# One expert phase of 23 blocks in place of two of 17 and 13, in an attention and mixture-of-experts kernel

**Trace summary.** The page is one execution under the profiler, slowest core; times in us unless marked ns, Lnnn a source line. Parts: engine busy times, 40 slices in busy tenths (PEclk is TensorE's granted clock), DMA queues, the critical chain, the costliest instruction groups (busy, mean ns, idle before and its releaser), DMA issues.

```text
span 203.6 us, 5684 instructions
## 1 busy us (share of the span) xinstructions
PE 176.2 (87%) x2087; PEld 131.6 (65%) x2088; DVE 139.7 (69%) x459; ACT 121.8 (60%) x234; POOL 66.3 (33%) x104
## 2 busy tenths in 40 slices
PE   6779799899999899999989979988989899999400
PEld 2558666665777668667666755764779778888300
DVE  2879686787886996987888399589576676433200
ACT  2354956746677587486667738537773867777100
POOL 7540110023100105012210301313127667777771
PEclk9999999999999999999999999999999999999975
DMA  6689950002300000000100100101674214931110
GB/s 186 178 330 317 361 165 0 8 3 106 108 3 3 0 5 26 29 0 3 52 3 6 52 3 0 56 0 56 181 207 141 78 66 129 299 113 51 62 43 0
DMA packets 14798, 17.46 MB, mean 86 GB/s; under 512 B 2575, under 2 KB 13103, under 8 KB 14770
## 3 DMA queue, kind: packets, MB, share of 16 engines
q1 hardware_dynamic: 11844, 10.91, 17.4%
q0 software_dynamic: 2208, 4.24, 5.9%
q10 hardware_dynamic: 720, 1.97, 2.9%
HBM read 10.72 MB, written 8.21 MB: 93 GB/s over the span
## 4 chain that ended last, share of the span: by engine, by line
PE 49%; DVE 19%; issue 9%; DMA 6%; POOL 6%; ACT 6%; POOLq 1%; ACTq 0%; SPq 0%; DVEq 0%
PE ps L432 11%; DVE nm L1122 7%; DMA ctxs<-in_ctx_dram 6%; PE two L625 5%; POOL out_dram L372 5%; PE ps L426 5%; PE ps L527 4%; PE two L516 4%; PE ps L625 3%; PE two L505 3%; PE ps L540 3%; PE two L609 2%; DVE qL L1048 2%; ACT pr L776 2%; PE ps L553 2%
## 5 line engine op out<-in xcount | busy, mean ns | idle before, releaser
L776 ACT ACTIVATE pr<-two,kpf 128x1024 f32<-128x1024 f32 x32 | 33.9, 1110 | 16.5 <-PE two L516 16.5
L1122 DVE TENSOR_REDUCE nm<-two 128x8 bf16<-128x960 f32 x32 | 35.4, 1149 | 1.0 <-PE two L484 0.8
L372 POOL DMA_INDIRECT out_dram<-ob,hb x30 | 29.4, 979 | 13.3 <-issue 6.9
L354 POOL TENSOR_TENSOR rs<-ve,mhalf 128x2 f32<-128x2 f32 x8 | 5.8, 729 | 53.9 <-DVE ve L978 53.9
L367 POOL DMA_INDIRECT rows_by_expert<-xr,slot x16 | 16.0, 1002 | 18.0 <-PE two L516 12.6
L358 POOL TENSOR_TENSOR rs<-ve,mhalf 128x2 f32<-128x2 f32 x8 | 5.7, 712 | 46.3 <-DVE ve L978 46.3
L625 PE MATMUL two<-ew,bT 128*128 x80 | 20.5, 379 | 0.0
L756 ACT ACTIVATE bT<-two 128x256 f32<-128x256 f32 x30 | 11.3, 382 | 11.3 <-PE two L609 11.0
L527 PE MATMUL ps<-pr,va 128*32 128x256 f32 x256 | 17.3, 385 | 0.6 <-ACT pr L776 0.6
L762 ACT ACTIVATE ob<-hb 128x256 f32<-128x256 f32 x30 | 17.7, 592 | 0.0
L783 ACT ACTIVATE ou<-ps 128x512 f32<-128x512 f32 x16 | 9.5, 596 | 13.1 <-PE ps L527 13.0
(11 more groups left out here) (148 smaller groups left out, 396.1 us busy)
## 6 DMA issues: line engine op xcount, KB each, us to landing
hb<-rows_by_expert SPq DMA_DIRECT2D x30, 130.0 KB, 2.7
rows_by_expert<-zer SPq DMA_DIRECT2D x2, 1040.0 KB, 8.4
xr<-in_x_dram SPq DMA_DIRECT2D x8, 256.0 KB, 4.4
ew<-in_expert_w_dram SPq DMA_DIRECT2D x2, 1024.0 KB, 8.8
ctxs<-in_ctx_dram ACTq DMA_DIRECT2D x1, 896.0 KB, 8.6
out_dram<-ob,hb POOLq DMA_INDIRECT x30, 2.4
w_nat<-in_Wk_dram ACTq DMA_DIRECT2D x1, 256.0 KB, 3.3
w_nat<-in_Wq_dram ACTq DMA_DIRECT2D x1, 256.0 KB, 4.2
```

The lines of the kernel that those rows point to most:

```text
L372: pool.indirect_dma_start(out_rows, bass.IndirectOffsetOnAxis(ap=hb[:, j % HR, C_ID:C_ID + 1].bitcast(U32), axis=0), ob[:, j % HR, :], Non ...
L776: act.activation(pr[:, 2 * g:2 * g + 2, :, :], two[g][:, :, :], ACT.Exp, scale=SCALE, bias=kpf[:, b:b + 1]).then_inc(s("a_exp"), 1)
L1122: v.tensor_reduce(nm[:, b % 2, h, :, :].rearrange("p c (r q) -> p r c q", r=NP)[:, 2 * g:2 * g + 2, :, 0:2], two[g][:, :, 0:G * S].rearran ...
```

**Old kernel.**

| | before |
|---|---|
| time, median of 3 runs (lowest, highest) | 205.37 us (205.29, 205.64) |
| the profiled execution's own time | 205.58 us |
| its span | 203.6 us |
| busy: PE, DVE, ACT, POOL | 87%, 69%, 60%, 33% |
| POOL stores of blocks (L372), 30 | 979 ns each |
| POOL scatters (L367), 16 | 1002 ns each |

**Reference program.**

```python
# x: (8, 256, 256); context: (8, 120, 256); 16 heads; 8 experts of 256 x 256
x = x + attention(layernorm(x), ctx, ctx)          # masked cross attention

def _L0_ffn_ref(x, router_w, router_b, expert_w, expert_b):
    hs = x.reshape(-1, h)                          # 2048 rows of 256
    logits = hs @ router_w + router_b
    probs = jax.nn.softmax(logits, axis=-1)
    idx = jnp.argmax(probs, axis=-1)
    gate = jnp.take_along_axis(probs, idx[:, None], axis=-1)
    expert_out = jnp.einsum('th,ehd->ted', hs, expert_w) + expert_b
    dispatch = jax.nn.one_hot(idx, expert_w.shape[0], dtype=hs.dtype) * gate
    return jnp.einsum('te,ted->td', dispatch, expert_out).reshape(b, s, h)

x = x + _L0_ffn_ref(layernorm(x), router_w, router_b, expert_w, expert_b)
```

**Patch.** All eight batches form one phase (16 row tiles, 23 blocks), so every block is worked behind the scatter of batch 7. The block steps are taken out of the places between the router steps of the last batches, on all engines; on TensorE idle matmuls (128x128 by 128x512, bf16, into a bank that nobody reads) stand in several of those places. The second buffer in DRAM, its zero fill, and its share of addresses and counts are gone; the first is larger. The core of the diff:

```diff
-    FB = (0, 5, B)
-    NSP = [(FB[p + 1] - FB[p]) * TH for p in range(2)]
+    FB = (0, B)
+    PH = len(FB) - 1
+    NSP = [(FB[p + 1] - FB[p]) * TH for p in range(PH)]
...
-            sp.dma_start(rows_d[1].rearrange("(e r) d -> r e d", e=E)[0:P], zeros).then_inc(s("d_z1"), 16)
-
...
@@ gpsimd @@
-            store_block(0)
-            store_block(1)
             scatter(B - 3)
             rsqrt2(B - 1)
-            store_block(2)
             scatter(B - 2)
-            store_block(3)
-            store_block(4)
             scatter(B - 1)
-            for j in range(5, NB):
+            for j in range(NB):
                 store_block(j)
...
@@ tensor @@
                         if i == B - 1:
-                            block_step(0)
-                            block_step(1)
                             c_logits(R)
...
             c_out_turn(B - 1)
-            block_step(2)
+            keep_warm(4)
             pe.wait_ge(s("v_on"), TH * (B - 1) + 1)
             c_hidden_turn(B - 2)
             c_norm_turn(B - 1)
-            block_step(3)
             r_ranks(B - 3)
             pe.wait_ge(s("a_hT"), B - 1)
+            keep_warm(2)
             c_project(B - 1)
-            block_step(4)
             c_logits(B - 2)
-            block_step(5)
-            block_step(6)
+            keep_warm(6)
             r_ranks(B - 2)
             c_hidden_turn(B - 1)
-            block_step(7)
+            keep_warm(2)
             c_logits(B - 1)
-            block_step(8)
-            block_step(9)
+            keep_warm(4)
             r_ranks(B - 1)
-            for j in range(10, NB + 2):
+            keep_warm(16)
+            for j in range(NB + 2):
                 block_step(j)
...
@@ scalar: block_step(0) to (8) gone from between the steps @@
             gate_exp(B - 1)
-            for j in range(9, NB + 1):
+            for j in range(NB + 1):
                 block_step(j)
...
@@ vector @@
                         if isC:
                             normalise(C)
-                        if i == B - 1:
-                            block_counts(0)
-                            block_rows(0)
-                            block_experts(0)
...
             route_logits(B - 1)
-            block_step(8)
             route_choice(B - 1)
-            block_step(9)
             slots(B - 1)
-            block_step(10)
-            block_counts(1)
-            block_step(11)
-            block_rows(1)
-            block_step(12)
-            block_step(13)
-            block_experts(1)
-            for j in range(14, NB + 2):
+            block_counts(0)
+            block_rows(0)
+            block_experts(0)
+            for j in range(2, NB + 2):
                 block_step(j)
```

More of the change, by code:

```diff
@@ L52, in xattn_moe_kernel @@
     bias_d = nc.dram_tensor("expert_bias_parts", [2, E, D], F32).ap()
-    rows_d = [nc.dram_tensor(f"rows_by_expert_{p}", [E * CAPR, CW], F32).ap() for p in range(2)]
+    rows_d = [nc.dram_tensor(f"rows_by_expert_{p}", [E * CAPR, CW], F32).ap() for p in range(PH)]
     out_rows = out.rearrange("b t d -> (b t) d")
@@ L137, in xattn_moe_kernel @@
         bef = sb("bef", [P, NBP[0]])
-        be = sb("be", [P, 2, 20], I32)
-        ra = sb("ra", [P, 2, 20], I32)
+        be = sb("be", [P, PH, NBP[0]], I32)
+        ra = sb("ra", [P, PH, NBP[0]], I32)
         hb = sb("hb", [P, HR, CW])
@@ L172, in xattn_moe_kernel @@
         NCONST = 19
-        NLATE = 12
+        NLATE = 10 + PH
         S_ = {}
@@ L180, in s @@
             return S_[name]
-        for n in ("d_w0 d_w1 d_w2 d_w3 d_e d_bqk d_mk d_kp d_bv d_bias d_z0 d_z1 d_c0 d_c1 d_sc0 d_sc1 d_ebs d_ebp "
+        for n in ("d_w0 d_w1 d_w2 d_w3 d_e d_bqk d_mk d_kp d_bv d_bias d_z0 d_c0 d_c1 d_sc0 d_ebs d_ebp "
                   "c_pool c_nm c_late c_ebp c_warm c_dve c_va v_bv a_T a_mk a_kbH a_kbL "
@@ L276, in load_block @@
                 sp.dma_start(hb[:, j % HR, :], rows_d[p][bass.ds(rows[n], P), :]).then_inc(s(f"d_hb{j % HR}"), 16)
-            for p in range(2):
+            for p in range(PH):
                 sp.wait_ge(s("v_be"), 2 * p + 1)
```

**Estimate beforehand.** The prediction took the last stretch to be bound by GpSimd's stores. Its terms, -2.6 for fewer stores, -2.1 for the freed chain and +7.5 for the round trip, sum to +2.8 us: 208.1 us, range 206.5 to 210.5.

**After the run.** Change in run time: +1.9%.

The changed kernel takes 209.77 us (median of 10 runs, 207.62 to 210.58) where the kernel before takes 205.39 us (10 runs, 205.29 to 208.74): ratio 1.0194, 95% interval 1.0158 to 1.023 (the ratios here come from the single executions and are not the quotients of the medians; here that would be 1.021). It is 4.4 us slower. The profiled execution took 209.91 us and spans 208.2 us; that of before took 205.58 us and spans 203.6 us. The two spans differ by 4.6 us, and the rest of this document accounts for those.

A forecast was written before the change was run, and what follows sets the result against it.

The forecast's parts named there:

- Only two stores fewer stand behind the last scatter, -2.6 us: GpSimd's tail: 23 stores behind the last scatter where 25 were before, at 1.28 us a store: -2.6 us.
- The freed router chain brings the last scatter forward by 2.1 us: Last batch's router chain: without interleaved blocks delaying it, the last scatter starts at about 164.5 for 166.58, -2.1 us.
- The round trip of the rows costs 8.8 us for the usual 1.3: Last scatter to first store: GpSimd idles through landing, load and first block's work, 8.8 us for 1.3: +7.5 us.
- The clock might fall and would then cost 1 to 3 us on top: TensorE ahead of the first block: idle some 4 us; if the granted clock fell here, 1 to 3 us more.
- It is faster only if the chain saves 5 us or more: Router chain up to the last scatter: saving 5 us or more instead of 2.1 gives about 204.8 us; faster 0.05.

The follow-up runs named there:

- a second version: The changed kernel with 32 idle matmuls in place of 16 ahead of the first block, the others as they are: 209.13 us, ratio 1.0108 to the kernel before.

**Why the prediction was right, and what it missed.**

The main cause: GpSimd issues both the scatters and the stores of the blocks, at 1.28 to 1.29 us each, and its line of stores sets the end. Before the change its next store came 1.27 us behind the last scatter, because blocks of the first phase were ready, and five stores had been done in gaps of the router chain. After it GpSimd waits 9.96 us for the rows of the last scatter to come back as a finished block, and all 23 stores follow. At full clock this gap costs 7.7 us more than before, while an earlier last scatter and two stores fewer behind it give back 2.7 and 2.3 us. The time went from 205.39 to 209.77 us, ratio 1.0194 (1.0158 to 1.023). The second cause is TensorE's clock, which fell to its half in two stretches of the tail. A version with enough idle matmuls to keep the clock at 1.00 parts the two. In us, from the traces:

| part of the span | before | changed | changed, full clock |
|---|---|---|---|
| start of the last scatter | 166.58 | 165.00 | 163.92 |
| from there to the next store | 1.27 | 9.96 | 8.97 |
| from there to the start of the last store | 30.70 | 28.75 | 28.41 |
| from there to the end | 5.05 | 4.49 | 4.50 |
| span | 203.6 | 208.2 | 205.8 |

At full clock the sum is -2.7 + 7.7 - 2.3 - 0.55 = +2.2 us, and the clock adds 1.1 + 1.0 + 0.3 = 2.4 us in the profiled execution. The -0.55 us behind the last store's start has no term in the prediction, and no run explains it.

Point by point:

- *Only two stores fewer stand behind the last scatter, -2.6 us.* Right: 22 steps in 28.41 us for 24 in 30.70, -2.3 us. That GpSimd's line is the limit was shown by leaving out nine of its 23 stores, every second one in the middle of the line, at full clock: from last scatter to last store 35.4 us for 37.4. TensorE, at 1.20 us a block, is close behind.
- *The freed router chain brings the last scatter forward by 2.1 us.* At full clock it was 2.7 us, in the changed kernel's own profile 1.6, since TensorE's turn of batch 7's rows and its router product ran at half clock.
- *The round trip of the rows costs 8.8 us for the usual 1.3.* The total is right at full clock: 8.97 us, and 8.90 in a second version. Two of its parts were off and nearly cancelled, which is luck. The prediction had 2.6 us for the scatter's landing, 2.7 for a load, 0.6 between them and 2.9 for the first block's work; the chain at full clock has 2.56, 2.13, 1.36 and 2.92. The time between is longer because TensorE's program turns three blocks before it multiplies the first, so that the third load is on the chain. That part is the order of the program and not the price of memory: the first block's turned copy was ready at about 169.8 us and its product began with the bias at 170.44, some 0.6 us (an estimate from these two times; no run has another order). That the round trip, in this order of the program, lies whole on the path was shown with one more load ahead of the blocks' loads: it made the gap 1.91 us longer and the last store 1.9 us later. The Trainium skill, in "Perfetto Trace Analysis", section "DMA Instruction — SWDGE (GPSIMD)", says that the end the profiler gives such an instruction is that of descriptor generation and not of the data's movement. The trace agrees: the changed kernel's last scatter shows 0.98 us busy, and the chain has its landing 2.50 us behind its start.
- *The clock might fall and would then cost 1 to 3 us on top.* It fell, and cost 2.4 us in the profiled execution, more than half of its excess of 4.6. This is the step that failed as far as the point forecast goes: the sum put it at nothing, since TensorE's idle stretch ahead of the first block, taken as some 4 us, was held to be short enough, by the tail of the kernel before, where the clock fell 5 us after the last matmul. In the changed kernel it fell at about 171 us after 2.65 us of idle time, and at about 157 us after 1.94 us amid the router chain, a place that the prediction didn't look at. The forecast of 208.1 us is 1.7 us below the measured 209.77, which lies inside the range because the range allowed for the clock. The Trainium skill, in "TensorE: Matmul & The Clock Gate", section "HAM oscillation — how this bites in real kernels", describes the case in which TensorE waits for a DMA, is throttled meanwhile, and begins the next work cold. The trace agrees in part. Behind the wait for the rows the clock was 0.50 from about 171 to 174.4 us, and the first product took 1.71 us for 0.86. But the work that ended the wait began at 169.78 us with the clock at 1.00, and the clock fell some 1.2 us into it and not during the wait.
- *It is faster only if the chain saves 5 us or more.* It saved 2.7 us at best.

That the clock was not the whole cause: with more idle matmuls, which kept it at full, the kernel took 208.57 us, ratio 1.0128 (1.0044 to 1.0212) to runs of the kernel before with a median of 207.15 us beside it, and its profiled span was 2.2 us over that of before. That it matters: without any idle matmul in the tail the kernel took 214.05 us, ratio 1.0371 (1.0309 to 1.0434), with a mean clock of 0.53 from 158 to 170 us and of 0.50 from 170 to 176. How much of the median's 4.4 us is the clock's, and not only of one profiled execution's 4.6, stays open: the times of the changed kernel and of the version at full clock overlap (207.62 to 210.58, 207.50 to 210.40). Which of the two falls weighs more in the median is open too.

Seven blocks fewer were not worthless. With two phases kept but all 30 blocks behind the router chain, at full clock, the kernel took 211.15 us, ratio 1.0229 (1.0167 to 1.029). Its last store started 40.3 us behind the last scatter's start, for 32.0 us in the kernel before: with the same 30 blocks, five more stores stand there, and the first comes 1.1 us later. What made the kernel before the fastest of all that write the whole output is that the first phase gave GpSimd work both in the router chain's gaps and during the last rows' round trip.

**What to carry to other kernels.**

Count the work behind the last dependency and not the work in all: removing seven of 30 stores moved only two off the end, and five stores that had filled GpSimd's idle time moved to it. A phase whose work is ready while another phase's data make a round trip through memory is worth that trip, here 7.7 us, against the padding that it adds. Where a merge leaves TensorE waiting, look at every idle stretch on the way to the end and not only at the longest (here the falls came behind 1.94 and 2.65 us), and fill them: between no idle matmuls in the tail and enough of them lay 6.1 us of span. Put the filler where the engine waits anyway: two idle matmuls of the change stand on the chain itself, with 0.60 us ahead of the last batch's projection (no run leaves these two out alone).

**What was not expected of the hardware.**

- The clock fell with TensorE at work. In the profiled execution of a version of the changed kernel with 32 idle matmuls for 16 ahead of the first block it went to 1.2 GHz at about 131 us, with no idle stretch over 0.23 us in the 4 us ahead of it, at a place where the kernel before ran at full clock in its profile, and cost 1.7 us. That version differs from the changed kernel only behind 160 us, so what it changes can't be the reason. The rows have the stretch, its length, busy time and count of PE, weight loads, DVE, ACT and POOL, then the clock, DMA share and GB/s:

```profile
128.00:130.00 2.00, 2.00 (x32) 1.85 (x27) 0.34 (x3) 1.73 (x2) 1.10 (x2) 1.00 0.03 8
...
131.00:132.00 1.00, 1.00 (x16) 0.56 (x16) 1.00 (x2) 0.02 (x1) 0.00 (x0) 0.60 0.37 133
132.00:134.00 2.00, 2.00 (x15) 1.01 (x7) 1.90 (x8) 0.60 (x1) 0.00 (x0) 0.50 0.00 0
```

- The same 1.94 us of idle time, after the same work, was followed by a fall in one execution (157 us in the changed kernel) and not in another (up to 158.48 us in the version just named, where the clock stayed at 1.00 behind it). An idle stretch doesn't settle it by itself; what does is not shown here.
- GpSimd's first store after its wait of some 8 us starts 0.81 us after the end of the sum that it waits for (172.89 for a sum that ends at 172.08, at full clock; 0.81 us in the changed kernel too); a later one, in the changed kernel, starts 0.27 us after it (199.84 for a sum that ends at 199.57).
